# Head quads of the raw edge rows: shifted copy of the tail quads in place of an indirect gather

### What does this kernel compute?

```
out1 = segment_sum(edge_attr, col, n);  out2 = segment_max(edge_attr, col, n)   # 96 wide each
out3 = out1 / max(cnt, 1)
h = concat([x, out1, out2, out3, u])            # 256 + 3*96 + 64
gnn = relu(h @ W1 + b1) @ W2 + b2 + xn
x = x + gnn + attention(xn);  x = x + routed_ffn(layernorm(x))
```

### Which lines change?

Only the tail quads are gathered, 49 indirect DMAs instead of 98. SyncE fills the head half of a group's buffer with two DMAs: a copy within SBUF from partitions 0..126 to 1..127, and for partition 0 up to four rows of a table `h0_d` in DRAM. The table has a row for each of the 49 tiles. It is made while the edge stage runs: the indices of partition 0 go through DRAM into 49 partitions, one indirect DMA gathers 49 quads, and SyncE stores them. The copies of group 0 are issued after the dump of chunk 47, those of group 1 after that of chunk 48, those of group g+2 at the head of SyncE's turn g, ahead of the stores of group g-1. Some semaphores are merged.

```diff
-            def gather_raw(e, nt, rows, done):
+            def gather_raw(e, nt, rows):
                 for t in range(nt):
-                    for i, to in enumerate((graw[e][0:rows, t, 0:4, :], graw[e][0:rows, t, 4:8, :])):
-                        nc.gpsimd.indirect_dma_start(
-                            out=to.rearrange("p i f -> p (i f)"), out_offset=None, in_=raw_v,
-                            in_offset=bass.IndirectOffsetOnAxis(ap=ic[e][0:rows, i, t:t + 1], axis=0)).then_inc(done, 16)
+                    nc.gpsimd.indirect_dma_start(
+                        out=graw[e][0:rows, t, 4:8, :].rearrange("p i f -> p (i f)"), out_offset=None, in_=raw_v,
+                        in_offset=bass.IndirectOffsetOnAxis(ap=ic[e][0:rows, 1, t:t + 1], axis=0)).then_inc(s_gt[e], 16)
...
+                def heads(g, e, n):
+
+                    nt, rows = shape(g)
+                    sp.wait_ge(s_gt[e], n)
+                    if isinstance(g, int) and g == 0:
+                        sp.wait_ge(s_h0, 48)
+                    sp.dma_start(graw[e][1:rows, 0:nt, 0:4, :], graw[e][0:rows - 1, 0:nt, 4:8, :]).then_inc(s_hd[e], 16)
+                    sp.dma_start(graw[e][0:1, 0:nt, 0:4, :].rearrange("o t i f -> o t (i f)"),
+                                 h0_d[bass.ds(g * GT, nt), :].rearrange("(o t) f -> o t f", o=1)).then_inc(s_hd[e], 16)
...
+                        sp.wait_ge(s_idx, 2)
+                        sp.dma_start(h0i_d[0:1, :], iHead[0:1, :]).then_inc(s_h0, 16)
+                    elif c == 44:
+                        sp.wait_ge(s_h0, 16)
+                        sp.dma_start(h0i[:, 0:1], h0i_d.rearrange("o t -> t o"), allow_slow_non_contiguous=True).then_inc(s_h0, 16)
+                    elif c == 46:
+                        sp.wait_ge(s_g0s, 16)
+                        sp.dma_start(h0_d[:, :], h0[:, :]).then_inc(s_h0, 16)
+                    elif c == 47:
+                        heads(0, 0, 64)
+                heads(1, 1, 64)
...
-                    def turn(g, e):
+                    def turn(g, e, h):
                         nt, rows = shape(g)
+                        if not isinstance(g, int) or g + 2 <= GROUPS:
+                            heads(g + 2, e, h * 64 + 64 + 16 * shape(g + 2)[0])
                         if not isinstance(g, int) or g >= 1:
                             store(g - 1)
...
-                for e, done in enumerate((s_g0r, s_ga[1])):
+
+                pool.wait_ge(s_h0, 32)
+                nc.gpsimd.indirect_dma_start(out=h0[:, :], out_offset=None, in_=raw_v,
+                                             in_offset=bass.IndirectOffsetOnAxis(ap=h0i[:, 0:1], axis=0)).then_inc(s_g0s, 16)
+                for e in range(2):
 
                     pool.wait_ge(s_max, (46 + e) * TQ + 1)
                     pool.wait_ge(s_sum, (46 + e) * TQ + 1)
-                    gather_raw(e, GT, P, done)
+                    gather_raw(e, GT, P)
...
                         if part == 0:
-                            if isinstance(g, int) and g == 0:
-                                dve.wait_ge(s_g0r, 32 * GT)
-                            else:
-                                dve.wait_ge(s_ga[e], (h if e else h - 1) * (48 * GT) + 48 * nt)
+                            dve.wait_ge(s_hd[e], h * 32 + 32)
+                            if not isinstance(g, int) or g >= 1:
+                                dve.wait_ge(s_ga[e], (h if e else h - 1) * (16 * GT) + 16 * nt)
```

More of the change, by code:

```diff
@@ L61, in build @@
     base_d = dram("base_d", (NODES, NF))
+    h0_d = dram("h0_d", (TILES, 4 * EF))
+    h0i_d = dram("h0i_d", (1, TILES), i32)
     att_d = dram("att_d", (NODES, NF))
@@ L171, in build @@
             fixi = sb("fixi", [P, 1], i32)
+            h0i = sb("h0i", [TILES, 1], i32)
             minus = sb("minus", [P, P], f32r)
@@ L195, in build @@
             aggT = [wb("aggT" + h, [P, 2, GT * P], f32r) for h in ("_hi", "_lo")]
+            h0 = nc.alloc_sbuf_tensor_at("h0", [TILES, 4 * EF], f32, offset=at[0])
             x2 = wb("x2", [P, GT, NF])
@@ L252, in build @@
             s_crow = sem("s_crow")
-            s_cbc = sem("s_cbc")
             s_csum = sem("s_csum")
@@ L276, in build @@
             s_xs = [sem(f"s_xs{i}") for i in range(4)]
-            s_run = sem("s_run")
-            s_diag = sem("s_diag")
             s_ct = sem("s_ct")
@@ L287, in build @@
             s_end = sem("s_end")
+            s_gt = [sem(f"b_gt{i}") for i in range(2)]
+            s_h0 = sem("s_h0")
             s_idx = sem("s_idx")
@@ L294, in build @@
             s_ic = sem("b_ic")
-            s_g0r = sem("b_g0r")
+            s_hd = [sem(f"b_hd{i}") for i in range(2)]
             s_g0s = sem("b_g0s")
@@ L298, in build @@
             s_one = sem("b_one")
-            s_u = sem("b_u")
             s_lb = [sem(f"b_lb{i}") for i in range(2)]
@@ L466, in node_stage @@
                     for g in range(2):
-                        turn(g, g)
+                        turn(g, g, 0)
                     with sp.Fori(1, 5) as h:
                         for e in range(2):
-                            turn(h * 2 + e, e)
+                            turn(h * 2 + e, e, h)
                     for g in range(10, 13):
-                        turn(g, g % 2)
+                        turn(g, g % 2, g // 2)
                     store(GROUPS)
@@ L507, in _ @@
                 neighbours(rows_v, rowi)
-                pool.wait_ge(s_idx, 1)
+                pool.wait_ge(s_idx, 2)
                 for e in range(2):
@@ L522, in _ @@
                 pool.wait_ge(s_dump[1], 16 * 24)
-                pool.wait_ge(s_run, 1)
+                pool.wait_ge(s_idx, 1)
                 nc.gpsimd.indirect_dma_start(out=fix[:, :], out_offset=None, in_=scan_d,
@@ L544, in gather @@
                         pool.sem_inc(s_ic, 1)
-                        gather_raw(e, nt, rows, s_ga[e])
+                        gather_raw(e, nt, rows)
                         gather_scan(e, nt, rows, s_ga[e])
@@ L595, in _ @@
                 step(nc.vector.tensor_scalar(nhalf[:, :], node[:, :], 0.5, None, ALU.add))
-                nc.vector.tensor_scalar(diag[:, :], ident[:, :], keepc[:, 0:1], None, ALU.mult).then_inc(s_diag, 1)
+                nc.vector.tensor_scalar(diag[:, :], ident[:, :], keepc[:, 0:1], None, ALU.mult).then_inc(s_end, 1)
                 run = mxs[1][:, :, :, :].rearrange("p q h f -> p (q h f)")[:, 0:Q]
@@ L607, in _ @@
                 step(nc.vector.tensor_copy(fixi[:, :], fixf[:, :]))
-                dve.sem_inc(s_run, 1)
+                dve.sem_inc(s_idx, 1)
                 step(nc.vector.memset(cs[:, 0, 0:1], -FMAX), False)
@@ L626, in row_ends @@
                     step(nc.vector.tensor_copy(crowf[:, :], crow[:, :]))
-                    dve.sem_inc(s_cbc, 1)
+                    dve.sem_inc(s_end, 1)
                 def centre_weights():
@@ L883, in aggregate @@
                             if isinstance(g, int) and g == 0:
-                                dve.wait_ge(s_g0s, 16 * GT)
+                                dve.wait_ge(s_g0s, 16 + 16 * GT)
                             dve.wait_ge(s_am, am0 + 2)
@@ L997, in node_stage @@
                     dve.wait_ge(s_wlo, LOWS + 4)
-                    nc.vector.memset(yr[:, :, NF:YROW], 0.0).then_inc(s_u, 1)
-                    dve.wait_ge(s_u, 1)
+                    nc.vector.memset(yr[:, :, NF:YROW], 0.0).then_inc(s_fixo, 1)
+                    dve.wait_ge(s_fixo, 3)
                     for part in range(3):
@@ L1385, in _ @@
                 pe.wait_ge(s_const, 2)
-                pe.wait_ge(s_cbc, 1)
+                pe.wait_ge(s_end, 2)
                 nc.tensor.matmul(psC[:, 0:TOP], ones[0:1, :], crowf[0:1, :], start=True, stop=True).then_inc(s_wrb, 1)
-                pe.wait_ge(s_diag, 1)
+                pe.wait_ge(s_end, 1)
                 nc.tensor.matmul(psKx[0][0:EF, 0:P], ones[:, 0:EF], diag[:, :], start=True, stop=True).then_inc(s_ct, 1)
@@ L1534, in _ @@
                 ins.then_inc(s_pt, 1)
-                pe.wait_ge(s_end, 1)
+                pe.wait_ge(s_end, 3)
                 nc.tensor.matmul(psR[:, 0:TILES], shift[:, :], Eend[:, :], start=True, stop=False)
```

### What did one profiled run look like?

One profiled execution on the slowest core, in us unless ns is written; L12 is line 12 of the kernel. 1 busy time (PEld: TensorE's weight loads), 2 busy tenths in 40 slices (PEclk: granted clock), 3 DMA queues, 4 the chain that ended last, 5 costly groups with the idle time before them and its releaser, 6 DMA issues. The chain is left out here.

```text
span 1315.2 us, 17070 instructions
## 1 busy us (share of the span) xinstructions
PE 1089.3 (83%) x5187; PEld 821.0 (62%) x5187; DVE 988.0 (75%) x2355; ACT 485.4 (37%) x1438; POOL 478.2 (36%) x344
## 2 busy tenths in 40 slices
PE   3298989999993685699898989988999902899997
PEld 1144545555542453588787877777888801688887
DVE  6999999999999996676775777767876466544452
ACT  3346756677731252123322332223323320332331
POOL 0088814885000035713542455225540040222321
PEclk9588999999986787799998989888999955699998
DMA  8799999999987997214332434243321120111100
GB/s 289 294 337 339 351 368 336 343 371 347 331 299 292 408 399 267 78 55 118 116 95 93 140 92 123 75 130 92 120 89 43 58 71 0 34 33 41 46 31 18
DMA packets 96014, 235.55 MB, mean 179 GB/s; under 512 B 13703, under 2 KB 68764, under 8 KB 89682
## 3 DMA queue, kind: packets, MB, share of 16 engines
q1 hardware_dynamic: 49890, 156.61, 32.2%
q10 hardware_dynamic: 31248, 44.71, 9.6%
q0 software_dynamic: 14816, 33.53, 9.6%
HBM read 154.25 MB, written 80.55 MB: 179 GB/s over the span
## 5 line engine op out<-in xcount | busy, mean ns | idle before, releaser
L355 POOL DMA_INDIRECT graw<-in_edge_attr,ic x98 | 119.7, 1221 | 75.6 <-DVE ob L793 39.2
L790 DVE SCALAR_TENSOR_TENSOR ob<-ob,mQ,mx 128x96 f32<-128x96 f32 x392 | 122.7, 313 | 4.7 <-issue 0.4
L793 DVE SCALAR_TENSOR_TENSOR ob<-ob,kQ,xb 128x96 f32<-128x96 f32 x392 | 122.4, 312 | 0.0
L552 POOL TENSOR_TENSOR bg<-bg,tg 128x1024 f32<-128x1024 f32 (+1 forms) x13 | 37.1, 2856 | 231.3 <-DMA tg<-att_d 231.3
L498 POOL DMA_INDIRECT near<-ends_d,blki x49 | 89.2, 1821 | 77.0 <-DVEq L699 62.4
L498 POOL DMA_INDIRECT near<-in_dst,rowi x49 | 87.8, 1792 | 57.8 <-DVEq L708 43.1
L1435 PE MATMUL psQ<-Wqk,xT 128*128 128x512 f32 (+1 forms) x196 | 102.4, 647 | 0.0
L1344 ACT ACTIVATE hT_hi<-psQ 128x512 fp32r<-128x512 f32 (+1 forms) x52 | 29.8, 573 | 172.6 <-PE psQ L1631 169.9
L778 DVE TENSOR_TENSOR xb<-xb 128x1536 f32<-128x1536 f32 x49 | 86.1, 1758 | 1.7
L776 DVE TENSOR_TENSOR mx<-xb 128x1536 f32<-128x1536 f32 x49 | 85.6, 1747 | 0.9
L1344 ACT ACTIVATE hT_hi<-psKx 128x512 fp32r<-128x512 f32 (+1 forms) x52 | 29.8, 574 | 124.5 <-PE psKx L1631 80.5
(11 more groups left out here) (454 smaller groups left out, 3423.2 us busy)
## 6 DMA issues: line engine op xcount, KB each, us to landing
xb<-in_edge_attr SPq DMA_DIRECT2D x49, 1536.0 KB
scan_d<-ob SPq DMA_DIRECT2D x49, 768.0 KB
yrow_d<-yr SPq DMA_DIRECT2D x48, 132.0 KB
xg<-in_x ACTq DMA_DIRECT2D x12, 512.0 KB
xT_d<-xT ACTq DMA_DIRECT2D x12, 512.0 KB
base_d<-dcur ACTq DMA_DIRECT2D x12, 512.0 KB
qT_d<-qT ACTq DMA_DIRECT2D x12, 512.0 KB
out_x<-xres SPq DMA_DIRECT2D x48, 128.0 KB
```

The lines of the kernel that those rows point to most:

```text
L355: nc.gpsimd.indirect_dma_start(out=to.rearrange("p i f -> p (i f)"), out_offset=None, in_=raw_v, in_offset=bass.IndirectOffsetOnAxis(ap=ic ...
L790: nc.vector.scalar_tensor_tensor(o[:, q, 0:EF], prev[:, 0:EF], mQ[:, bass.ds(c * TQ + q, 1)], mx[:, q, 0, :], ALU.min, ALU.max).then_inc(s ...
L793: nc.vector.scalar_tensor_tensor(o[:, q, EF:AGG], prev[:, EF:AGG], kQ[:, bass.ds(c * TQ + q, 1)], X[:, q, 0, :], ALU.mult, ALU.add).then_i ...
```

### How fast was the old version?

| | |
|---|---|
| time, median of 3 (lowest, highest) | 1324.73 us (1317.99, 1325.68) |
| profiled execution: its own time | 1316.94 us |
| its span | 1315.2 us, mean granted TensorE clock 0.893 |
| busy in the span | PE 1089.3 (83%), DVE 988.0 (75%), ACT 485.4 (37%), POOL 478.2 (36%) |
| raw gathers, L355 | x98, 119.7 us busy on POOL, median 981 ns, 0.30 us between two |
| 560 to 960 us, PE | busy 368.9 of 400 us; longest kind of wait: psR L50 <- DVE hT_lo L932, 14.5 us in 4 waits |
| 560 to 960 us, DVE | no wait on graw or grow; longest: hT_lo L932 <- ACT hT_hi L1344, 42.7 us |
| 560 to 960 us, POOL | waits on tg<-att_d 193.1 us in 9 waits |
| 480 to 520 us | DMA share 0.88, 313 GB/s |
| 520 to 560 us | PE busy 24.5 of 40 us, DMA share 0.34 |

### What happened to the run time?

Change in run time: +11.1%.

With the change the kernel takes 1468.69 us (median of 10 runs, 1467.56 to 1472.98) against 1323.38 us for the kernel before (10 runs). The ratio is 1.1108, 95% interval [1.1086, 1.113]. The prediction was 1323 us, with a range from 1311 to 1332.

A forecast was written before the change was run, and what follows sets the result against it. The prediction took TensorE to bound the node stage, with zero gain in its 12 turns and -1 us between the stages. 1324.7 - 1 was given as about 1323.5; it predicted 1323 us, range 1311 to 1332.

The forecast's parts named there:

- SyncE's copy of 0.8 MB, which I estimate at 4 to 8 us: Node-stage turns: the copy starts once the tails have landed, while scan gathers still run, so both are there about when before.
- The slack that the prediction had found: Node-stage turn: GpSimd idles 23.5 us until a load lands; the change takes 5 us from a stretch with some 20 us slack.
- SyncE's stores of the group before start later by some us; nothing needs them soon: Node-stage turns: SyncE's stores are delayed by some us, claimed harmless, with no cost counted in the sum.
- the copy of group 0 runs ahead of the dump and that of group 1 beside the fix gather, 0 to 2 us: Between the stages: a cost of 0 to 2 us, against the last dump landing 1 to 2 us sooner with half the gathers.
- The way in which it might end slower: Node stage: VectorE's first aggregate waits 5 us in each of 11 turns, giving 1380 us; slower by over 1%: chance 0.09.
- is not on that path: Node stage: TensorE bounds, VectorE never waits for a gather, and GpSimd, which the change relieves, is off the bounding path.
- the expected gain in the 12 turns is zero: Node stage: four gathers of 1.25 us fewer a turn, 5 us, come out of slack and so gain nothing.
- PE's 368.9 busy us of 400 as a bound: Node stage, 560 to 960 us: TensorE is busy 368.9 of 400 us and so bounds.
- The sum of the forecast itself, 1324.7 less 1: Whole kernel: -1 us from between the stages, zero from the turns, table hidden behind the edge stage, about 1323.5 us.

### Why was the prediction wrong?

**The main cause.** SyncE's copy covers 127 partitions, and it ran on one of the 16 DMA engines: 24 GB/s at a DMA share of 0.07, some 32 us for 762 KB by that rate. SyncE was held by it, its later loads came late, and with them each turn of the node stage. With the same copy cut into 112 and 15 partitions the kernel took 1279.3 us instead of 1468.7, 3.75% less than the kernel before. Cut into 122 and 5 it moved at 48 to 51 GB/s and a share of 0.13, about two engines. Filled from DRAM with 127 partitions it took 1468.7 us again, so neither SBUF nor the shift is to blame. The Trainium skill, "DMA: Bandwidth & Descriptors", section "Why a DMA increments its semaphore by 16 and not by 1", says that the number of engines is the largest one up to 16 that divides the slowest dimension of both sides, and names 127 partitions as a case of one engine. By that rule, the trace agrees: one engine of 16 is 0.0625, and the windows show 0.07.

**The step that failed: "SyncE's copy of 0.8 MB, which I estimate at 4 to 8 us".** The estimate named no transfer that it was taken from, and 762 KB in 4 to 8 us would be some 100 to 195 GB/s. At the 24 GB/s that were measured the copy lasted some 32 us, four times the upper bound. The slack that the prediction had found was real: with a cut into 122 and 5 partitions, SyncE was held 11.6 us at each copy and the turns were still 38 us.

**The step built on it: "SyncE's stores of the group before start later by some us; nothing needs them soon".** The stores did not matter, the loads behind them did. SyncE's queue took nothing more while the one engine was behind: it stood 26 to 27 us at the next issue. The loads of a later group came out late, so GpSimd's addition, the tail gathers and the next copy came late too, and SyncE's round of 55 us set the turn in place of TensorE. Of the 153.7 us by which the profiled span grew, 112.6 us are from there.

**Between the stages: "the copy of group 0 runs ahead of the dump and that of group 1 beside the fix gather, 0 to 2 us".** The order was right and the size wrong. The last dump was issued at 541.0 us instead of 504.7, and 40.4 us went there.

**The way in which it might end slower** was named rightly: copies so slow, or SyncE so late, that VectorE's first aggregate waits in each turn. VectorE waited 164.6 us in ten turns. It was priced at 5 us a turn, where the turns grew by 12.4 us, and the 40 us between the stages were left out of it, so even that came to 1380 us only. All ends more than 1% slower together were given a chance of 0.09. (The sum of the forecast itself, 1324.7 less 1, is 1323.7 and not about 1323.5, which changes nothing.)

**A second step failed unseen, the other way: GpSimd "is not on that path", so "the expected gain in the 12 turns is zero".** Fewer gathers are worth 3.5%. With the head gathers of groups 2 to 12 left out of the kernel before, and nothing put in their place, it took 1268.2 us against 1316.7. With the head gathers put back beside the copy cut into 112 and 15, the kernel took 1306.1 us against the same 1316.7, so of its gain of 3.75% only 0.6% was left. The profile before held the sign: ScalarE stood up to 7.9 us behind finished matmuls, for 31.1 us in four waits marked "remote", and started again about 1.5 us after the last of twelve gathers; TensorE ran dry for 2.6 to 4.7 us, and came back at a granted clock of 1.2 GHz. The prediction read PE's 368.9 busy us of 400 as a bound, and asked neither after ScalarE's stands nor after the granted clock of 0.94. What links the gathers to ScalarE's stand is not shown. The sum of the bytes moved is not it, since the kernel with the cut copy moves as many as the kernel before (235.70 against 235.55 MB) and is faster; but whether it is the number of the gathers, their time on GpSimd or the bytes that they move themselves was not told apart.

### What carries over to other kernels?

Look at the partition count of every DMA: one with 127 ran at 24 GB/s, and a second DMA for the odd rest cured it. The Trainium skill, "DMA: Bandwidth & Descriptors", section "Rules for kernel authors", advises against cutting a transfer into two halves of the partitions, since both use all 16 engines. The copy of 127 partitions is another case: uncut it showed one engine's share, and the cut took the kernel from 1468.7 to 1279.3 us. Where one queue issues both a slow transfer and the loads of a later group, ask whether the loads become late, as they did here behind a stand of 27 us. And a busy share of 92% on the bounding engine is not its bound: ask of the other 8% what ended it and which clock followed.

### What did the runs show of the hardware that was not expected?

- A transfer of 127 partitions ran at 24 GB/s and a DMA share of 0.07 from SBUF as from DRAM, and 122 and 5 partitions at 48 to 51 GB/s and 0.13. In a turn of the node stage 112 and 15 partitions together held SyncE for 1.7 us at their issue, 122 and 5 for 11.6 us, 127 for 26 to 27 us at the DMA that followed.
- SyncE stood 27 us at the issue of a 6 KB transfer behind a slow one, and up to 44.3 us between the stages.
- Twelve indirect DMAs in a row (16 us on GpSimd) went with stands of up to 7.9 us on ScalarE, eight in a row (11 us) with 3.5 us at most.
- In a stand of TensorE of 4.3 us, from 694.1 to 698.4 us, the granted clock fell from 1.0 to 0.5 (1.2 GHz), and it was still 0.5 from 700 to 702 us, with TensorE at full work again; from 704 us it was 1.0.
